# Adding the down and O outputs on VectorE into preloaded staging blocks, in a transformer layer on eight cores

### What does this kernel compute?

```python
# x: (8, 2048, 2048) f32; 16 heads of 128, 4 key/value heads; FFN 2048 -> 8192 -> 2048, int8 weights
def qmatmul(x, w_int8, scale):
    return (x @ w_int8) * scale

xn = layernorm(x)                              # last axis, eps 1e-5
Q, K, V = xn @ W_q, xn @ W_k, xn @ W_v
Qr, Kr = rope(Q), rope(tile(K, 4 times))       # V is tiled too
out = softmax(Qr @ Kr.T / sqrt(128)) @ V
attn = out @ W_o
ffn = qmatmul(silu(qmatmul(xn, w_gate, s_gate)) * qmatmul(xn, w_up, s_up), w_down, s_down)
return x + attn + ffn
```

### Which lines change?

The output blocks of down and O groups are no longer copied by ScalarE and added by the store. There are six staging buffers. SyncE's queue loads the block as it stands so far (from the input `xT` the first time, from `outT` later) into a buffer, up to a group ahead; VectorE adds the PSUM block to it in place, for down groups with the scale; SyncE's queue stores the buffer plainly. The early copy of the input to `outT` goes. In the last chunk the down groups 3 to 7 are each followed at once by the O group of the same blocks, which adds to the same buffers, so that those blocks are loaded and stored once for both; the O groups 0 to 2 come last. A tail so has 44 loads and 44 plain stores of such blocks in place of 64 adding stores. The forms for the O groups are loaded one by one from ScalarE's queue at every other step of the tail's third to fifth group, and the pair's input forms `xf_scr` likewise after the last down group. After K and Q groups the weight sums of the next group come some steps earlier. The fusion's two temporary tiles `ft` lie in `rope_a`, which costs waits between the rotation and the fusion.

```diff
+    BUF, LOADS, STORES, BASE, DOWN = {}, {}, {}, {}, {}
+    NL, NS, OWNER, turn = [0] * 6, [0] * 6, {}, 0
+    BEFORE_GATE = {}
     for g, gr in enumerate(GR):
-        if gr.kind in ("down", "O"):
-            for i in range(4):
-                ST[(g, i)] = len(ST)
+        if gr.kind == "gate" and gr.k == 0:
+            BEFORE_GATE[g] = list(NS)
+        if gr.kind not in ("down", "O"):
+            continue
+        if gr.kind == "down" and gr.k == 0:
+            turn = 0
+        joined = gr.k >= ALONE and (gr.kind == "O" or gr.c == NCH - 1)
+        for i in range(4):
+            blk = (gr.pair, gr.k, i)
+            if gr.kind == "O" and joined:
+                d = DOWN[blk]
+                BUF[(g, i)] = BUF[d]
+                b = BUF[d]
+                STORES[(g, i)] = STORES[d]
+                LOADS[(g, i)] = None
+            else:
+                b = (4, 5, 0, 1, 2, 3)[turn % 6]
+                turn += 1
+                BUF[(g, i)], STORES[(g, i)] = b, NS[b]
+                NL[b] += 1
+                LOADS[(g, i)] = NL[b]
+                BASE[(g, i)] = OWNER.get(blk)
+                DOWN[blk] = (g, i)
+            if gr.kind == "O" or not joined:
+                NS[b] += 1
+                OWNER[blk] = (g, i)
+    ALL_STORES = list(NS)
...
-        stage = sb("stage", [128, 4, 512], F32)
+        stage = sb("stage", [128, 6, 512], F32)
-        ft = [sb("ft%d" % i, [128, 512], BF16) for i in range(2)]
+        ft = [ra[:].bitcast(BF16)[:, 512 * i:512 * i + 512] for i in range(2)]
...
+ALONE = 3
...
+                s += [("copy", g), ("wdiff", g, 1 if before else 0)]
...
-                s += [("sum1", g), ("wdiff", g, 1)]
+                s.append(("sum1", g))
+                if not before:
+                    s.append(("wdiff", g, 1))
+                if rotated:
+                    s.append(("wsum", g + 1, 0))
                 if before:
                     s.append(("nmax", g - 1))
             if j == 2:
                 s.append(("sum2", g))
+                if rotated:
+                    s.append(("wsum", g + 1, 1))
...
-                s.append(("wsum", g + 1, 0))
+                s.append(("wsum", g + 1, 2 if rotated else 0))
             if j == 4:
                 s += [("seed_d", g), ("out_a", g, 1), ("out_v", g, 0),
-                      ("store", g, 0), ("wsum", g + 1, 1)]
+                      ("store", g, 0)]
+                if not rotated:
+                    s.append(("wsum", g + 1, 1))
             if j == 5:
                 s += [("out_a", g, 2), ("out_v", g, 1), ("store", g, 1)]
+                if rotated:
+                    s.append(("wdiff", g + 1, 0))
             if j == 6:
-                s += [("out_a", g, 3), ("out_v", g, 2), ("store", g, 2),
-                      ("wsum", g + 1, 2)]
+                s += [("out_a", g, 3), ("out_v", g, 2), ("store", g, 2)]
+                if not rotated:
+                    s.append(("wsum", g + 1, 2))
             if rotated and j >= 4:
                 s.append(("nsum", g, j - 4))
+
+            if j < 2:
+                s.append(("pre", g, 2 + j))
+            elif j < 4:
+                s.append(("pre", g + 1, j - 2))
             out.append(s)
         return out
...
+                    if c == NCH - 1 and k >= 8 + ALONE:
+                        seq.append(group("O", pair, k - 8, k, k=k - 8))
+        for o in range(ALONE):
             seq.append(group("O", pair, o, o + 8, k=o))
...
-        if slot == 15:
-            return [("oload", t // 32)]
+        if slot >= 17 and slot % 2 == 1 and slot < 31:
+            return [("oload", t // 32, (slot - 17) // 2)]
...
+        last_down = max(g for g in tail[half] if groups[g].kind == "down")
...
+                back = after - 7 * (last_down + 1 - tail[half][0])
+                if half == 0 and back > 0 and back % 2 == 1 and back < 15:
+                    add("xback", back // 2)
...
 
-                if GR[g].kind in ("down", "O"):
-                    t.wait_ge(a_out, XA[g] + i + 1)
-                else:
-                    t.wait_ge(v_out, XV[g] + i + 1)
+                t.wait_ge(v_out, XV[g] + i + 1)
...
-                    elif GR[g - 1].kind in ("down", "O"):
-                        v.wait_ge(a_out, XA[g - 1] + 3)
...
                     if gr.kind in ("down", "O"):
+                        v.wait_ge(p_mm, 7 * g + 4 + i)
+                        blk = (gr.a, gr.b)[OUT_BLOCK[i]]
+                        st = stage[:, BUF[(g, i)], :]
+                        if LOADS[(g, i)] is None:
+                            v.wait_ge(v_out, XV[g - 1] + i + 1)
+                        else:
+                            v.wait_ge(l_pre[BUF[(g, i)]], 16 * LOADS[(g, i)])
+                        if gr.kind == "down":
+                            v.scalar_tensor_tensor(st, ps[i][:], sd_sb[:, blk:blk + 1],
+                                                   st, ALU.mult,
+                                                   ALU.add).then_inc(v_out, 1)
+                        else:
+                            v.tensor_add(st, ps[i][:], st).then_inc(v_out, 1)
                         continue
...
-                                if n:
-                                    v.wait_ge(l_st[q], 16 * (n // 4))
+                            for q in (2, 3):
+                                if BEFORE_GATE[g][q]:
+                                    v.wait_ge(l_st[q], 16 * BEFORE_GATE[g][q])
                         v.wait_ge(v_sc, 2)
                         v.scalar_tensor_tensor(gg[i], th[i % 2], 1.0, ps[i][:],
                                                ALU.add, ALU.mult).then_inc(v_out, 1)
                     elif gr.kind == "up":
                         col = (gr.a, gr.b)[OUT_BLOCK[i]]
-                        if i == 0 and NUP[g]:
-                            v.wait_ge(g_ff, 5 * NUP[g])
+                        if i == 0:
+
+                            v.wait_ge(g_rope, 4 * NRO[g])
+                            if NUP[g]:
+                                v.wait_ge(g_ff, 5 * NUP[g])
                         if i == 2 and gr.k == 0:
...
-                        dst = (ft[0][:], ft[1][:], F[:, 1, gr.k, :], F[:, 0, gr.k, :])[i]
+                        dst = (ft[0], ft[1], F[:, 1, gr.k, :], F[:, 0, gr.k, :])[i]
...
+                        if i == 0 and NUP[g]:
+                            v.wait_ge(g_ff, 5 * NUP[g])
...
-                    else:
-                        n = ST[(g, i)]
-                        blk = (gr.a, gr.b)[OUT_BLOCK[i]]
-                        if n >= 4:
-                            s.wait_ge(l_st[n % 4], 16 * (n // 4))
-                        if gr.kind == "down" and gr.k == 0 and i == 0:
-                            u = LAST_UP[(gr.pair, gr.c)]
-                            s.wait_ge(v_out, XV[u] + 4)
-                        if gr.kind == "down":
-                            s.activation(stage[:, n % 4, :], ps[i][:], AF.Copy,
-                                         scale=sd_sb[:, blk:blk + 1]).then_inc(a_out, 1)
-                        else:
-                            s.activation(stage[:, n % 4, :], ps[i][:],
-                                         AF.Copy).then_inc(a_out, 1)
+                elif what == "oload":
+
+                    pair, f = it[1], FORM[it[2]]
+                    if it[2] == 0:
+                        s.wait_ge(p_mm, 7 * LAST_XF[pair] + 7)
+                        s.wait_ge(l_ao, 32 * 8 * (pair + 1))
+                        s.wait_ge(l_af, 16 * 40 * (pair + 1))
+                    X = XF if pair == 0 else FF
+                    s.dma_start(X[:, f, :, :], ofs[pair, f]).then_inc(l_of[pair][f], 16)
+                elif what == "xback":
+
+                    f = FORM[it[1]]
+                    if it[1] == 0:
+                        s.wait_ge(p_mm, 7 * LAST_DOWN[(0, NCH - 1)] + 7)
+                        s.wait_ge(l_xs, 112)
+                    s.dma_start(FF[:, f, :, :], xfs[:, f, :, :]).then_inc(l_xf[f], 16)
                 elif what == "score":
...
-                elif what == "store" and GR[it[1]].kind in ("down", "O"):
-                    g, i = it[1], it[2]
-                    gr = GR[g]
-                    n = ST[(g, i)]
-                    blk = (gr.a, gr.b)[OUT_BLOCK[i]]
-                    c = 1024 * gr.pair + 512 * OUT_TILE[i]
-                    g_.wait_ge(l_res[gr.pair], 256)
-                    g_.wait_ge(a_out, XA[g] + i + 1)
-                    g_.dma_start(outd[128 * blk:128 * blk + 128, c:c + 512],
-                                 stage[:, n % 4, :],
-                                 accum_op=ALU.add).then_inc(l_st[n % 4], 16)
...
-                elif what == "resid":
-                    q = it[1]
-                    r, c = 128 * (q % 16), 1024 * (q // 16)
-                    y.dma_start(outd[r:r + 128, c:c + 1024],
-                                xTd[r:r + 128, c:c + 1024]).then_inc(l_res[q // 16], 16)
-                elif what == "oload":
-
-                    pair = it[1]
```

(96 more changed lines are left out.)

7 lines of the change are left out of this document (2 added, 5 removed).

### What does the profiler show before the change?

How to read it: one execution, slowest core, us unless ns; L and a number is a source line. 1 busy time by engine, 2 the same in 40 slices (tenths; PEclk the granted TensorE clock), 3 DMA queues, 4 the chain that set the end, 5 groups by cost and what they waited for, 6 DMA issues and landing times.

```text
span 3989.9 us, 59862 instructions; the slowest of 8 cores (3939.7 to 3989.9 us)
## 1 busy us (share of the span) xinstructions
PE 3484.3 (87%) x15522; PEld 1518.3 (38%) x15522; DVE 2349.4 (59%) x3612; ACT 1337.6 (34%) x2102; POOL 1166.3 (29%) x1128
## 2 busy tenths in 40 slices
PE   4779998999989998996668999899998999899677
PEld 2334443444334443442223444344443444344233
DVE  5667755777457744773225775577656775577233
ACT  3223333333433343341112333333343334333111
POOL 0222332333233232333112223233332333233222
PEclk8889999999999999998789999999999999999888
DMA  8443377434932286228996227722493229522898
GB/s 212 149 121 97 107 111 131 110 114 103 145 80 82 72 138 94 85 87 128 172 148 112 71 80 107 138 74 76 87 148 83 90 71 123 96 92 80 171 117 103
DMA packets 154937, 439.56 MB, mean 110 GB/s; under 512 B 48656, under 2 KB 63008, under 8 KB 119680
## 3 DMA queue, kind: packets, MB, share of 16 engines
q0 software_dynamic: 81104, 334.64, 43.3%
q1 hardware_dynamic: 73520, 101.08, 11.2%
HBM read 264.51 MB, written 127.14 MB: 98 GB/s over the span
## 4 chain that ended last, share of the span: by engine, by line
PE 59%; DMA 26%; DVE 6%; issue 4%; POOL 3%; ACT 1%; SPq 0%; DVEq 0%; POOLq 0%; ACTq 0%
PE ps L474 49%; DMA outT<-stage 16%; PE pss L521 4%; PE psv L535 4%; DMA rb<-rec_scr 2%; DMA of_scr<-fst 2%; DMA rec_scr<-rT 2%; POOL qr L964 2%; DMA x_t<-x_nat 2%; DVE rope_b L714 1%; DVE rope_b L713 1%; PE psv L505 1%; DMA tot_scr<-rb 1%; POOL fst L1025 1%; DVE bst L582 1%
## 5 line engine op out<-in xcount | busy, mean ns | idle before, releaser
L904 ACT ACTIVATE ex<-pss,biasq 128x512 bf16<-128x512 f32 x1024 | 700.5, 685 | 902.2 <-PE pss L521 864.4
L474 PE MATMUL ps<-ff,wpl 128*128 128x512 bf16 x3648 | 860.1, 384 | 11.0 <-DVE scr L646 11.0
L474 PE MATMUL ps<-xf,wpl 128*128 128x512 bf16 x3648 | 853.7, 382 | 0.3 <-issue 0.3
L474 PE MATMUL ps<-xf,wsm 128*128 128x512 bf16 x2736 | 681.3, 398 | 174.6 <-ACT stage L882 66.5
L474 PE MATMUL ps<-ff,wsm 128*128 128x512 bf16 x2736 | 674.4, 395 | 138.1 <-ACT stage L882 66.2
L646 DVE TENSOR_TENSOR scr<-ps,scr 128x512 f32<-128x512 f32 x228 | 157.6, 691 | 845.6 <-PE ps L474 459.3
L474 PEld LDWEIGHTS ps<-ff,wpl 128*128 128x128 bf16 x3648 | 358.8, 99 | 456.7 <-issue 49.6
L474 PEld LDWEIGHTS ps<-xf,wpl 128*128 128x128 bf16 x3648 | 357.5, 99 | 441.5 <-issue 30.3
L1005 POOL DMA_DIRECT2D outT<-stage x320 | 284.1, 917 | 807.2 <-ACT stage L882 540.5
L631 DVE TENSOR_TENSOR wsm<-wpl 128x1024 bf16<-128x1024 bf16 x684 | 480.8, 709 | 1.2
L474 PEld LDWEIGHTS ps<-xf,wsm 128*128 128x128 bf16 x2736 | 271.9, 101 | 533.2 <-issue 246.5
(11 more groups left out here) (100 smaller groups left out, 2292.3 us busy)
## 6 DMA issues: line engine op xcount, KB each, us to landing
outT<-stage POOLq DMA_DIRECT2D x320, 256.0 KB, 11.6
wpl<-wg POOLq DMA_DIRECT2D x64, 1024.0 KB, 4.7
wpl<-wu POOLq DMA_DIRECT2D x64, 1024.0 KB, 4.8
wpl<-wd POOLq DMA_DIRECT2D x64, 1024.0 KB, 8.0
x_t<-x_nat SPq DMA_DIRECT2D x16, 1024.0 KB, 5.9
wpl<-wq POOLq DMA_DIRECT2D x16, 1024.0 KB, 10.6
outT<-xT SPq DMA_DIRECT2D x32, 512.0 KB, 6.9
rb<-rec_scr SPq DMA_DIRECT2D x64, 256.0 KB, 5.3
```

The costliest lines, as they stand in the source:

```text
L474: mm = t.matmul(ps[b][:], stationary(g, j, d), src[:, f, d, :], start=(j < 3 and d == 0), stop=(d == 7), skip_group_check=True)
L904: s.activation(ex[:, n % 8, :], pss[e % 2][:], AF.Exp, bias=biasq[:, jq % 2, q:q + 1], scale=INV_SQRT_HD).then_inc(a_s, 1)
```

### What were the times without the change?

| what | value |
|---|---|
| time, median of 2 runs (lowest to highest) | 3982.56 us (3958.02 to 4007.09) |
| profiled execution: its time | 3991.41 us |
| its span on the slowest core | 3989.9 us |
| TensorE matmuls busy | 3484.3 us (87%) |
| VectorE busy | 2349.4 us (59%) |
| ScalarE busy | 1337.6 us (34%) |
| GpSimd busy | 1166.3 us (29%) |
| DMA, adding stores `outT<-stage` | 320 of 256 KB, median 11.6 us from issue to landing |
| share of the chain that ended last: matmuls `ps`, DMA `outT<-stage` | 49%, 16% |

### What did the forecast say?

The tails were taken as bound by DMA: about 225 us lost there, less a 50 us stall and 30 us of late transfers, gives 145 us; 3982.6 - 145 = 3837 us, 8 in 10 between 3775 and 3905 us.

### Did it help?

The kernel now needs 5.8% less time.

| | before | after |
|---|---|---|
| time, median of all runs (lowest to highest) | 4001.03 us (3958.02 to 4390.7) | 3767.62 us (3747.81 to 4282.5) |
| ratio of the times, 95% interval | | 0.942 (0.9378 to 0.9462) |
| span of the profiled execution, slowest core | 3989.9 us | 3752.8 us |
| TensorE's mean granted clock, core by core | 0.940 to 0.946 | 0.960 to 0.968 |

What follows compares the result with a forecast made beforehand.

Steps and rivals of the forecast that it cites:

- The tails: In the two tail windows about 225 us are lost, lowered clock included; less 50 and 30 us, 145 us come back.
- a stall for the reload of the attention forms: At the first joined O group, a tail's fifth group: about 25 us of stall in each tail, 50 us.
- late loads and stores: Another 30 us given back while O weights, attention forms and stages share the DMA engines.
- the step that failed: Outside the two tail windows: gains of about 20 us offset about 20 us of extra VectorE work in the stretches.
- The cost of more work on VectorE: In the stretches, extra VectorE work costs about 20 us, offset by gains outside the windows.
- The way to the other side: In-order VectorE and SyncE stop; 48 stretch down groups lose 3 us each, tails stay DMA-full: 4070 us; slower: 0.03.

### Why the forecast of the size was wrong, point by point

The main cause of the measured outcome is the adding store, and the engines that had to wait for it in front of TensorE's work. An adding store of 256 KB landed in 11.6 us, a plain one from the same queue in 5.8 us, and in the kernel before ScalarE, which copies the blocks, waited 549 us for such stores. With the 320 stores made plain and nothing else touched (the sums are then left out, so this kernel is only a measure), the time was 0.916 of the time before (0.912 to 0.919), a larger gain than the change's own 0.942 (0.938 to 0.946). The change takes the loss away in two ways, and both count. It moves the copies to VectorE and six buffers: with that, the old order and all 320 stores still adding, the ratio is 0.966 (0.956 to 0.977). And it joins O groups to down groups and replaces the addition in the store by a load and a plain store. With everything of the change kept but the stores adding, the ratio is 0.947 (0.938 to 0.957), not told apart from the change's own across chips; on one chip that kernel took 3803 to 3852 us, and the kernel after with only the weight sums in the old order, so with plain stores and loads, 3776 and 3783 us. With plain stores and loads but no O group joined, the same chip gave 3831 and 3843 us.

**The tails.** The forecast was that in the two tails (down and O groups with no attention between) TensorE had lost 225 us to waits and a lowered clock, and that 145 us of it would come back. Measured over eight cores, the tails went from 638 to 504 us, 134 us. The net of this step held; that it came so near is partly luck, as two of its terms missed in opposite directions. The granted clock of the first tail rose from 0.82 to 0.88, of the second from 0.86 to 0.93.

**What the tails still lose.** The forecast put 50 us on a stall for the reload of the attention forms, which the joined order needs at the fifth group, and 30 us on late loads and stores that share the DMA engines with weights and forms. For the forms themselves TensorE waited 1.6 us in the first tail and 0.8 us in the second. The second term was the real one, and three times as large: 97 us, in which TensorE stood behind VectorE and VectorE before a block that was to be loaded. Five such stops in the tails were over 10 us on the slowest core, 95 us together. Three of them in the trace of the kernel after:

```profile
1821.89 3.57 PE L520 MATMUL ps<-ff,wsm 128*128 128x512 bf16 x8 [22.52 <-DVE stage L723]
...
1854.08 2.29 PE L520 MATMUL ps<-xf,wsm 128*128 128x512 bf16 x5 [16.17 <-DVE stage L723]
...
2006.68 3.57 PE L520 MATMUL ps<-xf,wsm 128*128 128x512 bf16 x8 [27.85 <-DVE stage L727]
```

VectorE's own waits behind the first and the last of them:

```profile
1817.91 0.75 DVE L723 SCALAR_TENSOR_TENSOR stage<-ps,sd_sb,stage 128x512 f32<-128x512 f32 x1 [21.75 <-DMA stage<-outT]
```

```profile
2001.99 0.69 DVE L727 TENSOR_TENSOR stage<-ps,stage 128x512 f32<-128x512 f32 x1 [27.48 <-DMA stage<-outT]
```

SyncE's queue shows why the first load was issued late. It issues the block loads and also the last attention stores, in order, and the latter wait for GpSimd one by one, 10.8 us in four waits:

```profile
1790.27 0.39 SPq L1194 DMA_DIRECT2D of_scr<-fst  x1
...
1803.02 0.32 SPq L1194 DMA_DIRECT2D of_scr<-fst  x1
1803.43 0.39 SPq L1156 DMA_DIRECT2D outT<-stage  x1
1803.97 0.35 SPq L1146 DMA_DIRECT2D stage<-outT  x1
1806.53 0.32 SPq L1194 DMA_DIRECT2D of_scr<-fst  x1
1807.00 6.89 SPq L1146 DMA_DIRECT2D stage<-outT  x3
```

The load that VectorE waited for until 1817.91 us is the one issued at 1803.97 us, behind the fourth of the attention stores. Of the 21.75 us, about 8 passed before the issue and 13.8 us between issue and landing, where the median is 5.8 us; the DMA engines were full, share 0.99 from 1804 to 1818 us, with 1 MB blocks of weights on their way. For the stop of 16.17 us the load was issued at 1827.34 us and landed 18.6 us later, amid the seven attention forms of 1 MB that ScalarE's queue issued from 1818.10 to 1834.58 us: so the forms did cost time here, as traffic in front of a block and not as a wait for a form. For the last stop the load was issued at 1977.09 us, when the plain store of the same buffer had landed after 15.7 us, and took 24.8 us; the pair's seven input forms of 1 MB had just been issued from ScalarE's queue (1952 and 1965 us), and the share was 0.98 at 265 GB/s from 1975 to 2007 us. All this is read from the trace; no run moved the form loads or the attention stores.

The Trainium skill, "DMA: Bandwidth & Descriptors", section "Issuing engines are not separate DMA queues", says that DMAs of whichever engine run on the same 16 DMA engines and interleave. The trace agrees: a block load on SyncE's queue took 24.8 us to land while forms from ScalarE's queue were on their way.

**The stretches: the step that failed.** The forecast gave everything outside two windows in the tails, so above all the stretches (the groups with attention woven in, 3334 of the 3974 us), about 20 us of gain and 20 us of cost, so nothing. The stretches became 105 us shorter (3334 to 3229 us, medians of eight cores), and that is why the time fell by 233 us and not by 145 us. The forecast took TensorE's waits for the output copies as all that the adding stores cost, and in the stretches those are only 13.4 of 211 us. It did not follow ScalarE's own waits. ScalarE works in order, and in the stretches it stood 218 us for adding stores: 148 us before copies of down blocks, and 71 us before the first gate of a chunk, as the staging buffers are also the gate's temporary tiles (13.65 us from 682 us of the trace on, for instance). The exponentials stood behind it. TensorE's wait is then booked on the exponentials, 80.2 us in all, of which 40.6 us came right behind the gates' stops and 38.7 us right behind the copies', and on the copy of the attention's result, 28.3 us. After the change they are 1.0 and 5.6 us. Three runs bear this out: with plain stores, and ScalarE still making every copy, the wait at that gate fell to 3.30 us, TensorE's for the exponentials to 2.3 us, and the stretches were 118 us shorter; with VectorE copying into six buffers TensorE's wait for the exponentials was gone and the stretches were 84 us shorter although the stores still added; with a fifth buffer but ScalarE copying, the wait for the exponentials stayed at 70.5 us, most of it now at the gates, and the stretches were only 23 us shorter.

**The cost of more work on VectorE.** 20 us were forecast. VectorE is busy 2551.2 us instead of 2349.4 us, and the busy time itself shows nowhere. What shows is TensorE waiting in the stretches for its additions, 36 us in place of 13.4 us for the copies, while VectorE waits for loads.

**The order of the weight sums.** With the weight sums after K and Q groups made earlier, TensorE's wait for the rotation fell from 93.2 to 77.2 us, and it was 96.0 us again with the old order. In the time this effect could not be told from noise.

**The way to the other side**, an in-order VectorE or SyncE stopping at late loads or unfinished stores, did come about, at 97 us in the tails. It was priced at 3 us for each of the 48 down groups in the stretches, 144 us, where TensorE waited 36 us for additions in all; and its time of 4070 us does not follow from that price (144 us on the forecast would be 3981 us, on the time before 4127 us).

Open: how the 84 us that VectorE's copies into six buffers took out of the stretches divide between the engine that copies and the number of buffers; no run with VectorE and four buffers was made.

### What carries over to other kernels?

A wait that TensorE has for one engine can be caused by another one's transfer: follow the waits of the engine that is named, in its own order, before a stage is called free of the cost that is to be removed. An adding store is to be priced against a plain one of the same size and queue, here twice the time to landing, and anything that waits for its buffer should not stand in front of work that feeds TensorE. The traces suggest, though no run tried it, that a queue that prefetches blocks should not also carry stores that wait for slow producers, and that large loads should not be issued just ahead of small ones that something waits for.

### What did the runs show of the hardware?

The addition in a store was dear. Making 320 stores of 256 KB plain removed 20480 packets (64 for each) from GpSimd's queue at the same bytes, and the queue's share of the 16 DMA engines fell from 43.3% of 3989.9 us to 32.8% of 3707.0 us, that is from 1728 to 1216 us: by estimate 1.6 us of all 16 engines for each addition, as the same queue also carries the weight loads. GpSimd's issue of such a store was shorter too, 545 ns against 917 ns. The profile before alone does not show this price, as its 11.6 us to landing could have been time behind other transfers.

The Trainium skill, "DMA: Bandwidth & Descriptors", section "SWDGE vs HWDGE vs iDMA", says that accumulating DMAs can only be issued from GpSimd. The kernels here fit that: only the plain stores moved to SyncE's queue, where they also land in 5.8 us; no run here issued an adding store from another engine.
